# Layer 0 attention: the weighted sum of each block of keys in two halves of the queries, two steps apart

**Profiler page.** How to read it: one execution, slowest core, us unless ns; L and a number is a source line. 1 busy time by engine, 2 the same in 40 slices (tenths; PEclk the granted TensorE clock), 3 DMA queues, 4 the chain that set the end, 5 groups by cost and what they waited for, 6 DMA issues and landing times. The chain is left out here.

```text
span 1606.7 us, 22090 instructions
## 1 busy us (share of the span) xinstructions
PE 1364.4 (85%) x7829; PEld 673.5 (42%) x7829; DVE 1043.9 (65%) x2019; ACT 850.1 (53%) x1488; POOL 221.5 (14%) x335
## 2 busy tenths in 40 slices
PE   8999855999999999998449999999996899950298
PEld 4545421332433333333225555555553444420287
DVE  5433325879889889895438777777664343997732
ACT  3434330766667677677206656555553445859231
POOL 0000000010222222222210000000000001436000
PEclk9999985999999999999659999999997899985599
DMA  8756646122242432333130143333321000315022
GB/s 267 257 199 233 223 164 185 41 88 73 82 121 67 120 110 78 99 109 106 56 117 3 56 122 102 91 102 104 91 66 40 1 0 40 127 74 228 29 92 91
DMA packets 87918, 170.79 MB, mean 106 GB/s; under 512 B 14585, under 2 KB 49156, under 8 KB 86276
## 3 DMA queue, kind: packets, MB, share of 16 engines
q1 hardware_dynamic: 87812, 169.42, 32.9%
HBM read 108.27 MB, written 60.31 MB: 105 GB/s over the span
## 5 line engine op out<-in xcount | busy, mean ns | idle before, releaser
L1184 DVE TENSOR_REDUCE b_neg_max<-b_score 128x1 f32<-128x512 f32 (+3 forms) x864 | 545.8, 664 | 177.7 <-PE b_score L795 89.4
L1007 ACT ACTIVATE b_probs<-b_exp 128x512 f32<-128x512 f32 (+1 forms) x864 | 463.9, 581 | 325.7 <-PE b_exp L818 164.0
L792 PE MATMUL b_score<-k_stack,q_stack 97*128 97x512 bf16 (+3 forms) x1024 | 363.0, 358 | 50.3 <-issue 20.7
L815 PE MATMUL b_exp<-q_stack,k_stack 100*128 100x512 bf16 (+3 forms) x1024 | 347.6, 343 | 18.8 <-DMA q_stack<-b_max_rows 15.9
L837 PE MATMUL b_av<-b_probs,values 128*17 128x512 f32 (+3 forms) x2048 | 231.1, 523 | 1.3 <-ACT b_probs L1007 1.0
L792 PEld LDWEIGHTS b_score<-k_stack,q_stack 97*128 97x128 bf16 x1024 | 101.1, 99 | 309.8 <-DVE b_neg_max L1184 148.7
L1711 PE MATMUL f_down<-f_w_downT,f_tmp 128*128 128x256 f32 x384 | 86.1, 389 | 88.0 <-DVE f_tmp L1393 88.0
L1074 POOL CAST b_max_parts<-b_neg_max 128x16 bf16<-128x16 f32 x64 | 14.6, 228 | 969.3 <-DVE b_neg_max L1184 905.7
L815 PEld LDWEIGHTS b_exp<-q_stack,k_stack 100*128 100x128 bf16 x1024 | 100.5, 99 | 96.5 <-ACT b_probs L1007 22.7
L1711 PEld LDWEIGHTS f_down<-f_w_downT,f_tmp 128*128 128x128 f32 x384 | 75.0, 196 | 99.5 <-DVE f_tmp L1393 88.8
L795 PE MATMUL b_score<-diag_qk,minus_big 128*128 128x128 bf16 x512 | 114.9, 226 | 0.0
(11 more groups left out here) (206 smaller groups left out, 1824.1 us busy)
## 6 DMA issues: line engine op xcount, KB each, us to landing
q_stack<-s_q SPq DMA_DIRECT2D x384, 64.0 KB
s_k<-a_part_k SPq DMA_DIRECT2D x48, 256.0 KB, 4.2
k_stack<-s_k SPq DMA_DIRECT2D x64, 192.0 KB
s_up<-f_up SPq DMA_DIRECT2D x6, 1536.0 KB, 5.1
s_va<-a_va SPq DMA_DIRECT2D x16, 544.0 KB, 4.1
values<-s_va SPq DMA_DIRECT2D x16, 544.0 KB, 4.0
a_mask_q<-mask_in SPq DMA_DIRECT2D x8, 1024.0 KB, 7.3
k_stack<-s_k SPq DMA_DIRECT2D x64, 128.0 KB
```

The costliest lines, as they stand in the source:

```text
L792: mm = pe.matmul(o, q, KS[half][0:R_MAX, h, 0:w], start=True, stop=not general)
L815: mm = pe.matmul(o, k, QS[half][0:NSTACK, h, q0:T], start=True, stop=not general)
L1007: nc.scalar.activation(probs[kc][:, h0:h0 + m, q0:T], exp_bank[n % RINGS][:, 0:m * w].rearrange("p (h n) -> p h n", h=m), ACT.Exp).then_in ...
L1184: nc.vector.tensor_reduce(neg_max[u][:, qt, h0:h0 + m], score_bank[n % RINGS][:, 0:m * w].rearrange("p (h n) -> p h n", h=m), AX.X, ALU.ma ...
```

**Timings so far.**

| what | before |
|---|---|
| time, median of three runs | 1609.23 us (1605.23 to 1611.23) |
| the profiled execution | 1608.38 us, span 1606.7 us |
| TensorE, busy share of the span | 85% |
| VectorE | 65% |
| ScalarE | 53% |
| row maxima of the scores, L1184 on VectorE | 545.8 us in 864 |
| exponentials, L1007 on ScalarE | 463.9 us in 864 |
| weighted sums, L837 on TensorE | 231.1 us in 2048 |

**Task.**

```python
scores = jnp.einsum('bqhd,bkhd->bhqk', qp, kp) / np.sqrt(D_K).astype(np.float32)
scores = jnp.where(mask[:, None, :, :] == 0, jnp.float32(-10000.0), scores)
attn = jax.nn.softmax(scores, axis=-1)
ctx = jnp.einsum('bhqk,bkhd->bqhd', attn, vp).reshape(B, Sq, D_MODEL)
```

**Patch.** In layer 0 `weigh` is called twice for each block of keys, once for queries 0 to 255 and once for queries 256 to 511. The first half stands in the step with s % 4 == 1, two steps ahead of where the whole sum stood; the second half stands in that old place. The waits for the exponentials, for the copy of `b_av` and for the values go with the first half, the signal `av_done` with the second. Layer 1 keeps one call.

```diff
-                def weigh(t, r, i, kc):
+                def weigh(t, r, i, kc, part, parts):
 
                     half, g = (r // G) % 2, r % G
                     pe.wait_ge(exp_done, exponents_through(t, kc))
-                    if kc == 0 and not (known(t) and t < 1):
+                    if kc == 0 and part == 0 and t > 0:
                         pe.wait_ge(out_copied, t)
-                    if kc == 0 and g == 0:
+                    if kc == 0 and part == 0 and g == 0:
                         pe.wait_ge(values_landed[half], 16 * (BEFORE + i + r // RING + 1))
-                    q0 = P * kc if causal else 0
+                    q0 = P * kc if causal else part * T // parts
+                    q1 = (part + 1) * T // parts
                     for j in range(4):
-                        mm = pe.matmul(av_bank[32 * j:32 * j + VW, q0:T], VA[half][:, kc, 4 * g + j, :], probs[kc][:, j, q0:T],
-                                       start=(kc == 0), stop=(kc == TT - 1), skip_group_check=True)
-                    mm.then_inc(av_done, 1)
+                        mm = pe.matmul(av_bank[32 * j:32 * j + VW, q0:q1], VA[half][:, kc, 4 * g + j, :], probs[kc][:, j, q0:q1],
+                                       start=(kc == 0 and part == 0), stop=(kc == TT - 1), skip_group_check=True)
+                    if part == parts - 1:
+                        mm.then_inc(av_done, 1)
...
-                        if s % 4 == 3:
-                            if s == 3 and there(t, t - 1):
-                                weigh(t - 1, r - 1, i, TT - 1)
-                            elif s > 3 and there(t, t):
-                                weigh(t, r, i, s // 4 - 1)
+                        parts = 1 if causal else 2
+                        if s % 4 == 3 or s % 4 == 1 and parts == 2:
+                            part = parts - 1 if s % 4 == 3 else 0
+                            if s < 4 and there(t, t - 1):
+                                weigh(t - 1, r - 1, i, TT - 1, part, parts)
+                            elif s > 4 and there(t, t):
+                                weigh(t, r, i, s // 4 - 1, part, parts)
```

**Predicted.** TensorE was taken to bound layer 0, busy 96.32 us of 100. Entries of 13 to 26 us and waits of 31 us add 44 to 57, of which 20 to 30 reach the end: 1633 us, up 24, range 1608 to 1654.

**Outcome.** Change in run time: +2.5%.

The changed kernel takes 1649.54 us, the median of 4 runs (1647.77 to 1652.73), against 1610.23 us before. The ratio is 1.0252, with a 95% interval of 1.0224 to 1.0281: some 39 us slower.

A forecast was written before the change was run, and what follows sets the result against it.

The forecast's parts named there:

- A fixed part of 0.1 to 0.2 us per added entry: TensorE in layer 0: each second entry into the column-strip sums pays it again, 128 times, 13 to 26 us.
- The wait for the copy of the accumulator: Layer 0, step 5: TensorE stands still for ScalarE's copy, some 1 us in each of 31 slots, 31 us.
- what the new places cost by themselves: First halves stand next to transposes and projections, so bursts without a new score grow longer there; no size given.
- Of 44 to 57 us added I expect 20 to 30 to reach the end: Layer 0: idle TensorE, 3.7 us in 100, and VectorE's score waits, 41.9 in 400, stand against the added time.
- That slots in which VectorE's normalization sets the pace absorb part: Layer 0: slots paced by VectorE's normalization take up part of TensorE's added time; no separate size.
- The way to the other side: Layer 0: evener scores end VectorE's ring waits, gaining about 20 us, about 1601 us; faster by over 0.5%: chance 0.08.
- One rival: Experiments' rival: the new places, beside transposes and near exponentials, cost time by themselves; no size or chance given.

**Why the prediction was right in its direction and its terms, and where it was mis-sized.**

The prediction was 1633 us with 1608 to 1654 as the range, slower; measured were 1649.54. It came out in the range, near its upper end: 39 us were added where 24 were forecast.

Layer 0 makes 128 weighted sums, one for each of the four blocks of keys in each of 32 slots; a slot has 16 steps, and the slots come in a cycle of four by what else TensorE has in them: the output projection, the next layer's queries, the feed-forward product, or nothing. The main cause of the slowdown is that TensorE, which sets the pace of layer 0, was given two kinds of lost time: 128 more passages from full-array matmuls into the four strips and back, and a wait for ScalarE's copy of the accumulator in each of 31 slots, 26.8 us in all. With a full-array matmul put between the two halves in the old place, which adds the passages and moves no sum to another step, the kernel took 1636.62 us against 1607.90, and layer 0 was 25.2 us longer. With the changed kernel's first half of block 0, the first of a group's four sums, moved back behind the copy, it took 1627.84 us instead of 1649.54, and layer 0 was 21.0 us shorter.

- A fixed part of 0.1 to 0.2 us per added entry, 13 to 26 us: right, at the upper end. Two halves apart take 1.28 to 1.30 us where the whole took 1.07, 0.21 to 0.23 for a passage, and the passages alone lengthened the layer by 25.2 us for 128 of them (an estimated 4 us of it are longer gaps in front of the work for the queries, in one slot of four). It is the passage and not the size of the matmuls: the two halves one right behind the other took 1612.00 us against 1608.93, ratio 1.0023 (1.0010 to 1.0037), 0.6 us of it in layer 0.
- The wait for the copy of the accumulator, some 1 us in each of 31 slots, 31 us: right in kind and in number, and somewhat too large. The sum starts 1.65 us after the start of the exponential matmul of step 4, where 1.6 was forecast, and the trace has 31 such waits, most of them of 0.78 to 0.85 us. In seven of them, in the slots in which VectorE normalizes and TensorE has nothing extra, the profile names an exponential as what ended the wait, but there too the sum starts 0.10 us behind the end of the copy. In the slots with transposes or projections on TensorE the wait reached the end whole: with it taken away, they were 0.89 to 0.91 us shorter in a full cycle, where the first half of block 0 had started 1.21 us behind the exponential matmul instead of 0.31. In the slots with a normalization and nothing extra on TensorE it cost nothing (15.10 us with the wait, 15.09 without).
- Not in the sum: what the new places cost by themselves. The first halves stand two steps earlier, right in front of projections and transposes. A projection right behind a half takes 1.82 to 1.83 us to the next start instead of 1.72 to 1.73, and in one slot of four the first half of block 3 starts 0.52 us behind the exponential matmul instead of 0.31. The slots with work of that kind grew by 1.83 us in a full cycle; after 0.90 for the wait and 0.21 to 0.23 for each of three passages, an estimate of 0.2 to 0.3 us is left for the places.
- "Of 44 to 57 us added I expect 20 to 30 to reach the end": this is the step that failed. The added time was as forecast: by the timeline 128 passages at 0.21 to 0.23 us are 27 to 29 us, and the waits 26.8, 54 to 56 together. But 37.8 us came out at the end of layer 0, so 16 to 18 did not, where the forecast took about 25 off. TensorE's idle time and VectorE's wait for scores were counted as room wherever they stood. In the kernel before, all 12.0 us for which TensorE is recorded as waiting for VectorE's maxima from 350 to 750 us lie in seven slots in which VectorE normalizes and TensorE has no projections. Two of these waits:

```profile
523.22 0.63 PE L859 MATMUL b_score<-ident_f,b_out 128*128 128x128 f32 x4 [0.54 <-DVE b_neg_max L1184]
524.20 0.39 PE L792 MATMUL b_score<-k_stack,q_stack 97*128 97x512 bf16 x1 [0.35 <-DVE b_neg_max L1184]
```

In the other slots there was hardly any room. VectorE's wait rose from 41.9 to 67.8 us in 400, since what was added stood on the engine that VectorE waits for. What did shrink is TensorE's own recorded wait for VectorE in the whole trace, from 21.6 to 12.4 us. And of the 16 to 18 us some 7 (32 passages at 0.21 to 0.23 us, an estimate) were not absorbed but never paid: the first half of block 0 takes 0.43 us to `turn_max` behind it and the second half 0.55 to the next score, 0.98 together, as the whole sum took.

- That slots in which VectorE's normalization sets the pace absorb part: true for one slot in four only. The slot with a normalization and no projections on TensorE went from 15.76 to 15.10 us, while the three others grew by 1.88, 1.72 and 1.80. The other slot with a normalization, in which TensorE also makes the next layer's queries, absorbed nothing.
- The way to the other side, that scores come more evenly and VectorE's ring waits vanish, was real in that one slot and nowhere else: 0.66 us on average in six slots, 4 us. In four of the six it was 0.35; two were longer before, at 16.44 us. The 20 us that the prediction set against the passages were half of VectorE's wait in 400 us, and layer 0 has 596.

One rival half holds and belongs beside this. Whole, unsplit sums in the earlier places, with block 0 kept late, took 1629.70 us: no added passage, no wait for the copy, and still 18.0 us longer in layer 0. There an early place costs a whole sum something by itself: by the starts in the timeline, 2.7 us in a cycle of four slots, of which 0.9 are a sum that waits for its exponentials, 0.8 are exponential matmuls of step 7 that wait for a bank, and some 0.6 are projections and transposes right behind a sum. In the changed kernel the first item is 0.2 us in a cycle, the second is absent from 400 to 700 us, and the third is the longer projections above. So the places carry a small part of its time; no run takes them away while passages and wait stay.

**What to carry to other kernels.**

Before splitting an operation into interleaved pieces, price the passage into and out of its mode on the engine that sets the pace, by the gaps between starts in the timeline: here 0.2 us a time, 25 us in all, while the same split without interleaving cost 0.6 us. When work moves earlier in a software pipeline, look up the last thing that it must wait for, above all a single accumulator that another engine has to empty, and put that engine's queue up to that point in figures. Count another engine's idle time as room only where that engine does not itself wait for the one that you load, and the loaded engine's own only in the slots in which it stands. Where a sum waits for two things, look at which of them ended just before it started: the profile named the wrong one in seven of 31 waits.

**What was not expected of the hardware.**

Doubling the number of instructions and weight loads of the strips cost nothing that matters: sixteen half-size float32 matmuls took 1.00 us from first start to the next score, eight full ones 0.98. Between a full-array matmul and the first strip matmul lie 0.31 us instead of 0.22, and a half sum then takes 0.55 to 0.56 us, more than half of 0.98. `turn_max`, whose matmuls the rows show as 128*12, started 0.31 us behind an exponential matmul before and starts 0.43 us behind the half of block 0 now, so that this half's passage cost nothing beside the wait; that the two share one passage is a reading of these figures and was not tested. The Trainium skill, on its page "TensorEngine Tiling (Array Packing)", section "Tiling Modes", says that changing the tiling mode, and not just the tile, drains TensorE. The trace agrees: a passage costs about 0.2 us, and halves that follow each other in the same mode cost nothing like it.
